# Group 0 of a grouped attention begins behind its first four slots of maxima; routing and scatter start later

**Trace summary.** One profiled execution on the slowest core, in us unless ns is written; L12 is line 12 of the kernel. 1 busy time (PEld: TensorE's weight loads), 2 busy tenths in 40 slices (PEclk: granted clock), 3 DMA queues, 4 the chain that ended last, 5 costly groups with the idle time before them and its releaser, 6 DMA issues.

```text
span 1297.4 us, 33343 instructions
## 1 busy us (share of the span) xinstructions
PE 1147.4 (88%) x11723; PEld 689.4 (53%) x11724; DVE 857.9 (66%) x1680; ACT 698.0 (54%) x1247; POOL 434.6 (33%) x401
## 2 busy tenths in 40 slices
PE   4767869999899475999998999999999999999997
PEld 4545647777576352444443677764444444444445
DVE  6855547877567587887775666666666666766733
ACT  3545446666544351555665455555555555555554
POOL 1057744444367410117675000002212334334320
PEclk9889979999899795999999999999999999999999
DMA  9613112111112200001311122210000000000002
GB/s 283 267 61 114 48 51 57 57 55 56 34 43 52 71 1 1 2 2 57 89 51 44 54 63 61 63 39 10 4 8 11 11 10 18 15 14 18 14 22 65
DMA packets 66259, 64.80 MB, mean 50 GB/s; under 512 B 11984, under 2 KB 57624, under 8 KB 66032
## 3 DMA queue, kind: packets, MB, share of 16 engines
q1 hardware_dynamic: 55632, 37.16, 9.7%
q0 software_dynamic: 10528, 26.23, 6.3%
HBM read 33.86 MB, written 29.23 MB: 49 GB/s over the span
## 4 chain that ended last, share of the span: by engine, by line
PE 67%; DVE 11%; issue 8%; POOL 7%; ACT 3%; DMA 2%; DVEq 1%; SPq 0%; ACTq 0%; POOLq 0%
PE PS L1333 19%; PE PS L1355 11%; PE PS L511 10%; POOL slots_in L348 6%; PE PS L1297 5%; PE PS L534 4%; PE PS L522 4%; DVE maxima L1546 4%; PE PS L536 2%; ACT arena L1464 2%; PE PS L1339 2%; PE PS L1304 1%; PE PS L499 1%; PE PS L1366 1%; PE PS L448 1%
## 5 line engine op out<-in xcount | busy, mean ns | idle before, releaser
L1546 DVE TENSOR_REDUCE maxima<-PS 128x2 f32<-128x1024 f32 (+1 forms) x256 | 294.8, 1158 | 154.1 <-PE PS L1304 98.0
L1464 ACT ACTIVATE arena<-PS 128x1024 f32<-128x1024 f32 x256 | 261.9, 1024 | 235.8 <-PE PS L1333 122.9
L1333 PE MATMUL PS<-arena 64*128 64x512 f16 (+3 forms) x2304 | 252.6, 325 | 14.4 <-ACT arena L1464 9.9
L1333 PEld LDWEIGHTS PS<-arena 64*128 64x128 f16 x2304 | 87.2, 94 | 158.5 <-issue 89.9
L511 PE MATMUL PS<-weights,xeT 128*128 x852 | 165.4, 331 | 4.0 <-ACT xeT L662 0.6
L1688 POOL CAST arena<-arena 128x1024 f16<-128x1024 f32 x29 | 30.7, 1057 | 410.4 <-ACT arena L1452 410.4
L348 POOL DMA_INDIRECT slots_in<-XN,slot x128 | 135.7, 1060 | 90.1 <-issue 47.1
L1355 PE MATMUL PS<-arena 128*32 128x512 f32 (+3 forms) x1536 | 157.0, 496 | 1.2 <-ACT arena L1464 0.9
L1297 PE MATMUL PS<-arena 64*128 64x512 f16 (+3 forms) x768 | 124.2, 334 | 12.4 <-DVE maxima L1546 6.0
L1333 PE MATMUL PS<-arena,shift_unit 64*128 64x512 f16 (+3 forms) x768 | 125.4, 323 | 0.0
L333 POOL TENSOR_TENSOR arena<-arena 128x408 f32<-128x408 f32 x71 | 74.6, 1051 | 96.8 <-DVE arena L1028 96.8
(11 more groups left out here) (184 smaller groups left out, 1992.7 us busy)
## 6 DMA issues: line engine op xcount, KB each, us to landing
slots_in<-gat POOLq DMA_DIRECT2D x2, 4608.0 KB, 21.3
xe<-slots_in SPq DMA_DIRECT2D x142, 64.0 KB, 1.8
slots_out<-ye SPq DMA_DIRECT2D x142, 64.0 KB, 1.5
arena<-in_w_in SPq DMA_DIRECT2D x4, 816.0 KB
arena<-in_b_in SPq DMA_DIRECT2D x1, 3264.0 KB, 17.2
arena<-in_w SPq DMA_DIRECT2D x4, 704.0 KB, 4.1
X<-in_x SPq DMA_DIRECT2D x4, 512.0 KB, 6.5
slots_in<-XN,slot POOLq DMA_INDIRECT x128, 2.2
```

Source lines behind the costliest of these rows:

```text
L1333: mm = pe.matmul(PS[:, first + half, at_col:at_col + width], left[rows, keys] if t < 3 else left[rows, :], right[rows, q % 2, c, m, querie ...
L1464: act.activation(prob1[:, x % 2, 2 * n:2 * n + 2, :], banks, ACT.Exp, scale=RANK ** -0.5).then_inc(exp1_done, 1)
L1546: dve.tensor_reduce(maxima1[:, q % 2, :, m, column], banks[:, :, 0:width], AX.X, ALU.max).then_inc(aux_free, 1)
```

**Starting point.**

- time, median of 3 runs: 1300.08 us (1299.8 to 1300.88)
- profiled execution, its own time / span: 1299.15 / 1297.4 us
- TensorE matmul busy: 1147.4 us, 88%
- VectorE busy: 857.9 us, 66%
- ScalarE busy: 698.0 us, 54%
- GpSimd busy: 434.6 us, 33%
- mean granted TensorE clock: 0.961

**Task.**

```python
# layer 1, xn = layernorm(x)
latent = xn @ basis_w.T                                  # rank 64
head_mats = 0.5 * (core + core.T) / 16 + (head_residual - head_residual.mean(0))
lt  = einsum('btr,hrs->bhts', latent, head_mats)         # 16 heads
att = softmax(causal(einsum('bhts,bus->bhtu', lt, latent) / sqrt(64)))
y   = (att @ (xn @ v_w.T + v_b)) @ o_w.T + o_b
# experts: top 2 of 8 per row, weights normalised
w, idx = top_k(softmax(xn @ Wg.T), 2)
moe = sum over the two of  w * (silu(xn @ W1.T) * (xn @ W3.T)) @ W2.T
x = x + y + moe
```

**Modification.** The prologue now ends behind group 0's first four pairs of blocks (slots 0 to 3). Its pairs 4 to 9 run in slots 0 to 2 of group 0, two pairs a slot; slot 2 also takes group 1's pairs 0 and 1 and the second shift of group 0, and group 1's pairs 2 to 9 run in slots 3 to 9, the last two in slot 9. The routing pieces each run three slots later, the scatter starts in slot (2, 0) instead of (1, 7), and its last slot, (4, 9), takes three tiles. The other hunks make the engines' loops follow that order.

```diff
         PROLOGUE = ([("latent", 0, 0)] + [("block", 0, x, n) for x in range(3) for n in range(2)]
-                    + [("shift", 0, 0), ("latent", 0, 1)] + [("block", 0, x, n) for x in range(3, NS) for n in range(2)]
-                    + [("shift", 0, 1), ("latent", 1, 0)])
+                    + [("shift", 0, 0), ("latent", 0, 1)] + [("block", 0, 3, n) for n in range(2)])
+        FIRST_BLOCKS = {0: [(0, 4), (0, 5)], 1: [(0, 6), (0, 7)], 2: [(0, 8), (0, 9)], 3: [(1, 2)], 4: [(1, 3)],
+                        5: [(1, 4)], 6: [(1, 5)], 7: [(1, 6)], 8: [(1, 7)], 9: [(1, 8), (1, 9)]}
+        FIRST_SMALL = {1: [("latent", 1, 0)],
+                       2: [("block", 1, 0, 0), ("block", 1, 0, 1), ("shift", 0, 1), ("block", 1, 1, 0), ("block", 1, 1, 1),
+                           ("latent", 1, 1)],
+                       4: [("shift", 1, 0)], 6: [("latent", 2, 0)], 9: [("route",)]}
+
+        def blocks_at(q, x, n):
+
+            if q == 0:
+                uses = [("block", of, i, m) for of, i in FIRST_BLOCKS[x] for m in range(2)]
+            else:
+                uses = [("block", q + 1, x, m) for m in range(2)] if q + 1 < NG else []
+            half = len(uses) // 2
+            return uses[n * half:(n + 1) * half]
...
-            return ([("route",)] if (q, x) == (0, 6) else []) + \
-                   ([("latent", q + 1, 1)] if x == 0 and q + 1 < NG else []) + \
+            if q == 0:
+                return FIRST_SMALL[x] if x in FIRST_SMALL else []
+            return ([("latent", q + 1, 1)] if x == 0 and q + 1 < NG else []) + \
...
                     scores(q, x, 0)
-                    if q + 1 < NG:
-                        block(q + 1, x, 0)
+                    for use in blocks_at(q, x, 0):
+                        small(use)
...
                         scores(q, x, 1)
-                    if q + 1 < NG:
-                        block(q + 1, x, 1)
-                    for use in small_uses(q, x):
+                    for use in blocks_at(q, x, 1) + small_uses(q, x):
                         small(use)
...
-                    if (q, x) == (0, 1):
+                    if (q, x) == (0, 4):
                         route_first_act(act, 1)
-                    if (q, x) == (0, 4):
+                    if (q, x) == (0, 7):
                         route_second_act(act, 1)
...
-                if (q, x) == (0, 0):
+                if (q, x) == (0, 3):
                     route.below_top()
...
-                if (q, x) == (1, 6):
+                if (q, x) == (1, 9):
                     route.slots(1)
...
-                        if use[0] == "latent":
+                        if pooled(use):
                             split(use[1], use[2])
-                    if (1, 7) <= (q, x) and scattered < NT:
-                        scatter_pool(pool, 1, scattered, scattered + 1)
-                        scattered += 1
+                    if (2, 0) <= (q, x) and scattered < NT:
+                        ahead = 3 if (q, x) == (MOE_AT - 1, NS - 1) else 1
+                        scatter_pool(pool, 1, scattered, scattered + ahead)
+                        scattered += ahead
```

More of the change, by code:

```diff
@@ L1159, in all_uses @@
                             yield "score", q, x, n
-                        if q + 1 < NG:
-                            yield "block", q + 1, x, n
+                        yield from blocks_at(q, x, n)
                     yield from small_uses(q, x)
@@ L1369, in small @@
             def small(use):
+                if use[0] == "block":
+                    block(use[1], use[2], use[3])
                 if use[0] == "latent":
@@ L1600, in small @@
             def small(use):
+                if use[0] == "block":
+                    block(use[1], use[2], use[3])
+                    if use[3] == 1:
+                        prepare_shift_at(use[1], use[2])
                 if use[0] == "latent":
@@ L1612, in route_piece @@
             def route_piece(q, x):
-                if (q, x) == (0, 0):
+                if (q, x) == (0, 3):
                     route.below_top()
-                if (q, x) == (0, 1):
+                if (q, x) == (0, 4):
                     route.first_choice()
-                if (q, x) == (0, 2):
+                if (q, x) == (0, 5):
                     route.first_hot()
-                if (q, x) == (0, 3):
+                if (q, x) == (0, 6):
                     route.second_choice()
-                if (q, x) == (0, 4):
+                if (q, x) == (0, 7):
                     route.second_hot()
-                if (q, x) == (0, 5):
+                if (q, x) == (0, 8):
                     route.sum_of_two()
-                if (q, x) == (0, 6):
+                if (q, x) == (0, 9):
                     route.two_weights()
-                if (q, x) == (0, 7):
+                if (q, x) == (1, 0):
                     route.scan(1)
                     route.scan(2)
-                if (q, x) == (0, 8):
+                if (q, x) == (1, 1):
                     route.scan(4)
                     route.scan(8)
-                if (q, x) == (0, 9):
+                if (q, x) == (1, 2):
                     route.scan(16)
@@ L1636, in route_piece @@
                     route.ranks(earlier)
-                if (q, x) == (1, 0):
+                if (q, x) == (1, 3):
                     route.tiles_of_expert()
-                if (q, x) == (1, 1):
+                if (q, x) == (1, 4):
                     route.ends_of_experts()
-                if (q, x) == (1, 2):
+                if (q, x) == (1, 5):
                     route.place()
-                if (q, x) == (1, 3):
+                if (q, x) == (1, 6):
                     route.experts_of_tiles()
-                if (q, x) == (1, 4):
+                if (q, x) == (1, 7):
                     route.table()
-                if (q, x) == (1, 5):
+                if (q, x) == (1, 8):
                     route.slots(0)
-                if (q, x) == (1, 6):
+                if (q, x) == (1, 9):
                     route.slots(1)
@@ L1664, in attention1_dve @@
                 for x in range(NS):
[L1665 to L1668, removed]
+                    for use in blocks_at(q, x, 0) + blocks_at(q, x, 1):
+                        small(use)
                     if (q, x - 1) in ROUND_AT:
```

**Forecast.** The prediction took VectorE to bound the kernel before group 0's first score, with TensorE nearly full from slot 3 on. 1300.1 - 4.5 + 7.7 = 1303.3 us, range 1298.5 to 1307.5.

**Outcome.** The kernel now needs 0.56% more time.

| | before | after |
|---|---|---|
| time, median | 1299.8 us (5 runs, 1295.13 to 1300.88) | 1306.0 us (5 runs, 1305.2 to 1306.48) |
| span of the profiled execution | 1297.4 us | 1303.7 us |
| its attention begins (first `latent` product of layer 1) at | 480.95 us | 478.93 us |

The medians differ by 6.2 us. The ratio of the runs is 1.0056, with a 95% interval of 1.0036 to 1.0075: slower (the two medians alone would give 1.0048). The two profiled executions differ by 6.4 us (1305.54 against 1299.15 us). Both kernels run the same code up to layer 1's attention, yet it began at 472.5 to 481.3 us in the profiled executions of this study.

A forecast was written before the change was run, and what follows sets the result against it.

The forecast's parts named there:

- The first score starts about 17 us earlier, and most of that is lost again by slot 3.: Group 0's start: first score at about 497 us, was 514.07; slot 3 at about 521 us, some 5 us earlier.
- The forecast's price of 1.09 us for a full reduction: VectorE before group 0's first score: 12 full reductions take 13.13 us back to back, 1.09 us each.
- Slots 3 to 9 give back half a microsecond.: Group 0, slots 3 to 9: one more pair of reductions gives back about half a microsecond, leaving 4.5 us by group 1.
- Six more scatters at 1.28 us cost 7.7 us.: GpSimd behind group 4's last latent split: twelve scatters instead of six, adding 7.7 us straight on the path.
- both terms of the sum: A gain of 4.5 us by group 1 and a loss of 7.7 us from six more scatters at the experts.

**Why the kernel became slower, and what the prediction missed.**

The kernel became slower because twelve scatters, not six, now stand between the last latent split of group 4 and the experts' first load, all on GpSimd, and once group 4 is done TensorE has nothing left to do meanwhile. The wait ahead of the experts grew from 4.39 us to 13.60 us, 9.2 us, while the new order of blocks had won only 2.75 us by then; the difference is 6.45 us, and the medians differ by 6.2 us. Two runs show it from both sides. With the scatter's tail put back and all else of the change kept, the wait was 4.23 us and the time 1293.0 us (ratio to before 0.9965, 0.9949 to 0.9981). With the old order and the scatter alone moved, the wait was 13.65 us and the time 1309.5 us (1.0085, 1.0064 to 1.0105). Outside this account, in the two profiled executions, the attention began 2.0 us earlier after the change, and the stretch from the experts' first product to the end took 1.9 us longer (587.4 us, before 585.5 us); the two cancel, and what makes either differ is not shown.

The forecast was 1303.3 us: 4.5 us won, 7.7 us lost. Step by step:

- **The first score starts about 17 us earlier, and most of that is lost again by slot 3.** Right. It came 17.5 us earlier, counted from the attention's first product, and slot 3 came 5.6 us earlier, where 5 had been forecast: the sixteen reductions (17.0 us) and the latent's copy fill VectorE in slots 0 to 2. The forecast's price of 1.09 us for a full reduction is a mean of ten full ones at 1.22 us and two narrower ones at 0.95 us; the sixteen are mixed much alike, so the sum held.
- **Slots 3 to 9 give back half a microsecond.** This failed: about 3.0 us were given back. From slot 3's first product to group 1's first exponential the changed kernel took 31.4 us, before 28.3 us, so group 1 began only 2.6 us earlier (+70.69 against +73.26 us, counted from the attention's first product). ScalarE's timeline, last exponential of group 0 and first of group 1, in the kernel before and then in the kernel after:

```profile
551.48 1.02 ACT L1466 ACTIVATE arena<-PS 128x1024 f32<-128x1024 f32 x1 [0.27 <-PE PS L1339]
554.21 1.02 ACT L1464 ACTIVATE arena<-PS 128x1024 f32<-128x1024 f32 x1 [1.71 <-PE PS L1339]
```

```profile
544.42 1.02 ACT L1477 ACTIVATE arena<-PS 128x1024 f32<-128x1024 f32 x1 [0.38 <-PE PS L1353]
549.62 1.02 ACT L1475 ACTIVATE arena<-PS 128x1024 f32<-128x1024 f32 x1 [4.17 <-PE PS L1353]
```

Three pieces add up to the loss. First, the clock, which the forecast left out. In 510 to 515 us TensorE was busy 2.59 us of 5, held by the reductions and the shift, and in 515 to 520 us it was granted 0.50, 1.2 GHz instead of 2.4. From slot 3's first product to its second exponential the changed kernel took 4.35 us, before 2.82 us, 1.5 us more; with the reductions of slots 0 to 9 reading half the columns the clock stayed at 1.00 and the stretch took 3.01 us. The Trainium skill, "TensorE: Matmul & The Clock Gate", Part 1, says that "the default state is throttled, and activity releases the throttle"; the trace agrees, from 0.50 in 515 to 520 us, with TensorE busy 4.39 us of 5, to 0.89 in 520 to 525 us.

Second, the products of group 1's extra pair of blocks in slot 9 (slots 3 to 9 now have eight pairs, before seven), 0.74 us on TensorE (544.22 to 544.96 us). Third, a hole of 0.78 us at the end of slot 9, counted from the starts of the products (the profile calls 0.61 us of it idle), where the routing's product needs a pair of banks that VectorE has not reduced yet. The routing's own products, 1.0 us, only moved from slot 6 to this place: they are part of the 2.5 us by which the distance shown above grew, but the slots ahead of it are shorter by as much.

With the scatter's tail put back and the reductions of slots 3 to 9 reading every second column the hole was 0.1 us, and group 1 began 1.5 us earlier. With those of slots 0 to 2 reading half as well, the stretch from slot 3 to group 1 took 28.3 us, what it took before the change. So lighter reductions win back as much as was lost, though they also leave VectorE less to do than before the change; each of the two was run once. In the changed kernel's execution the clock is about half of the loss, but its share varies: with only the scatter's tail put back, the same code up to here, slot 3 began 0.7 us later, the clock cost 0.8 us, and group 1 began at the same +70.66. Moving the extra pair to slot 4 gained nothing (+70.55 against +70.66): TensorE waited for the reductions there instead.

- **Six more scatters at 1.28 us cost 7.7 us.** Right in mechanism, but the price was too small: the stretch from the first to the last scatter behind the split grew from 6.41 us to 15.81 us, 9.4 us. Six intervals of 1.28 us are 7.7 us; the rest is one interval of 3.07 us instead of 1.28 us, between the fourth and the fifth of the twelve (an idle time of 2.10 us in front of it). Before, the same 2.10 us stood ahead of the split, where GpSimd waited for the split's input anyway (timeline of the kernel before):

```profile
692.68 0.97 POOL L348 DMA_INDIRECT slots_in<-XN,slot  x1 [2.10 <-issue]
...
697.83 1.04 POOL L1688 CAST arena<-arena 128x1024 f16<-128x1024 f32 x1 [2.90 <-ACT arena L1452]
```

The chain of waits of the kernel after shows it on the path (start, us, what):

```profile
701.28 2.10 issue
703.38 0.97 POOL slots_in L348
704.35 0.30 issue
...
712.27 2.24 DMA slots_in<-XN,slot
714.51 0.02 issue
714.53 1.74 DMA xe<-slots_in
```

So the direction was right, and both terms of the sum missed the same way: 2.75 us won for 4.5, 9.2 us lost for 7.7. No error hid another; the net loss came out at 6.45 us where 3.2 us had been forecast. The landing of the last scatter, 2.24 us from its issue, was in the wait before and after. The Trainium skill, "DMA: Bandwidth & Descriptors", "Anatomy of one DMA", gives about 2.0 us fixed plus the bytes' share for a DMA that GpSimd issues; the trace agrees with 2.24 us.

What stays open: why the median with the tail put back lies some 4 us lower than this account. In its profiled execution the attention began 6.4 us earlier than in the changed kernel's, behind a layer 0 that no edit touches. Most of that lies in layer 0's 64 scatters, which took 88.1 to 93.8 us in the seven profiled executions; what makes them vary was not tried, nor whether it accounts for the median. In the changed kernel two reductions of group 1, 2.35 us, stand ahead of the copy that slot 3's shift waits for; no run moved that copy ahead of them.

**What to carry to other kernels.**

When work moves earlier, look for the stage that later waits for the same queue's end: what an engine that works in order still has to issue behind its last hand-over stands on the path, whole, once nothing else hides it. Count the items behind that point before and after, and spread the surplus over slots where the engine is idle; here two tiles in each of three early slots turned the loss of 6.2 us into a gain, 2.4 us of it from the attention's first product to the experts. Starting an engine early into a stretch that another engine bounds buys little: of the 17.5 us by which the first score came earlier, 2.75 us were left at the end of group 4. It can also cost the clock, here 1.5 us.

**What the runs showed of the hardware.**

Behind the last split of group 4 the scatters that GpSimd issues come about 1.28 us apart. But an idle time of 2.10 us, not 0.30, stood in front of the 29th and the 57th of layer 1's 64 in both kernels, 28 apart. In the other five profiled executions the 57th had it too, and the 29th 2.11 to 3.12 us. In layer 0 the 57th had 2.10 us as well, the 29th 2.2 to 5.4 us. In layer 1 the pause cost nothing where GpSimd waited afterwards, and 1.8 us where it did not. What makes it was not tried.
